# Column sums of the softmax folded by transfers and GpSimd before the transposes, and head outputs moved to later steps

## The edit

After a unit's last accumulation, four transfers move psumw, 128 x 1024, into a tile fold of 128 x 4 x 256: columns m*256 to m*256+255 of all 128 rows go to partitions 32m to 32m+31, four rows side by side in each. At step 5 of the next unit GpSimd adds the four to one in two operations; at step 6 TensorE transposes two 128 x 128 tiles; at step 7 VectorE sums groups of 32 in one reduction from PSUM. The eight transposes and eight accumulating copies of ScalarE go. Head output matmuls of a pair run at steps 5 to 20 and 23 to 36 (that is, to step 4 of the next pair; in the last pair to step 31) instead of 0 to 12 and 15 to 31; the value weights are transposed and multiplied at steps 10, 21 and 22 instead of 6, 13 and 14. In the first pair the banks of the down weights are transposed before those of gate and up. VectorE's accumulation is as before, the first tile of each unit a plain product.

```diff
-    CSTEP, CEV = 3, (3, 5)
-    T_AT, M0_AT, M1_AT = 6, 13, 14
-    T_EV, M0_EV, M1_EV = 7, 14, 15
+    FOLD_AT, SUM_AT, SUM_EV = 5, 6, 7
+    T_AT, M0_AT, M1_AT = 10, 21, 22
+    T_EV, M0_EV, M1_EV = 11, 22, 23
...
-    YRANGE = [(0, M0_AT - 1), (M1_EV, STEPS - 1)]
-    YSUM = [CSTEP, 2 * QT + CSTEP]
+    YRANGE = [(5, M0_AT - 1), (M1_EV, STEPS + 4)]
+    YSUM = [QT, 3 * QT]
     def y_schedule(phase, last=False):
         t0, t1 = YRANGE[phase]
...
+        if phase and last:
+            t1 = STEPS - 1
+        total = QT * YM
+        if not phase:
+            return {t: total * (t - t0 + 1) // (t1 - t0 + 1) for t in range(t0 - 1, t1 + 1)}
+        return {t0 - 1: 0, **{t: 3 + -(-(total - 3) * (t - t0) // (t1 - t0)) for t in range(t0, t1 + 1)}}
...
+        fold = wdraw[:, :, :].rearrange("p c n -> p (c n)")[:, 0:S].rearrange("p (q n) -> p q n", n=FC)   # FC = 256
...
+            def fold_sums(n, par):          # sync engine
+                sp.wait_ge(acc_done, n * QT + QT)
...
+                sp.wait_ge(sums_mm, n)
+                for m in range(P // FR):    # FR = 32
+                    rows = psumw[:, par, m * FC:(m + 1) * FC]
+                    sp.dma_start(fold[m * FR:(m + 1) * FR, :, :], rows).then_inc(fold_in, 16)
...
+            def add_folds(n):               # GpSimd
+                pool.wait_ge(fold_in, n * (16 * P // FR) + 16 * P // FR)
+                nc.gpsimd.tensor_tensor(fold[:, 0:2, :], fold[:, 0:2, :], fold[:, 2:4, :], ALU.add)\
+                  .then_inc(fold_add, 1)
+                pool.wait_ge(fold_add, n + 1)
+                nc.gpsimd.tensor_tensor(fold[:, 0, :], fold[:, 0, :], fold[:, 1, :], ALU.add).then_inc(fold_done, 1)
...
+                    if t % QT == FOLD_AT and not (first and t < QT):
+                        add_folds(p * UNITS + t // QT - 1)
+                    for wrap, phase, tile in y_scales(t, first, last):
+                        y_add(y_count(p - wrap, phase) + tile, tile, 1 - phase)
+                        if last and phase and not wrap:
+                            residual(tile)
...
-            def sum_rows(n, unit, half):    # ScalarE
-                act.wait_ge(sums_mm, n)
-                for i in range(QT // 2):
-                    at = half * (QT // 2) + i
-                    tile = misc[:, i * P:(i + 1) * P]
-                    last = nc.scalar.activation(tile, tile, ACT.Copy, accum_out=colsum[:, unit, at:at + 1])
-                last.then_inc(sums_done, 1)
...
+            def run_sums(p, j, ffn=0):      # TensorE
+                n = sums_count(p, j)
+                pe.wait_ge(fold_done, n)
...
-                for i in range(QT // 2):
-                    at = half * (QT // 2) + i
-                    last = nc.tensor.transpose(misc[:, i * P:(i + 1) * P],
-                                               psumw[:, j % 2, at * P:(at + 1) * P], ident[:, :])
+                for i in range(FC // P):
+                    last = nc.tensor.transpose(misc[:, i * P:(i + 1) * P], fold[:, 0, i * P:(i + 1) * P],
+                                               ident[:, :])
                 last.then_inc(sums_mm, 1)
...
+            def sum_rows(n, unit):          # VectorE
+                dve.wait_ge(sums_mm, n)
+                nc.vector.tensor_reduce(colsum[:, unit, :].rearrange("p (m h) -> p h m", h=FC // P),
+                                        misc[:, 0:FC].rearrange("p (h m r) -> p h m r", h=FC // P, r=FR),
+                                        AX.X, ALU.add).then_inc(sums_done, 1)
...
                 if i == YP + 1:             # TensorE, after the last pair
-                    run_sums(PAIRS - 1, UNITS - 1, 0)
                     pe.wait_ge(hT_lo, (NB + 1) * DC)
                     gate_up(0, (0,))
-                    run_sums(PAIRS - 1, UNITS - 1, 1)
+                    run_sums(PAIRS - 1, UNITS - 1)
```

More of the change, by code:

```diff
@@ L46, in adaln_block @@
     HID = wq_gate_d.shape[0]
+    FR = 32
     SCALE = float(DH) ** -0.5
     DC = D // P
+    FC = S * FR // P
     QT = S // P
@@ L84, in y_schedule @@
         t0, t1 = YRANGE[phase]
[L85 to L95, removed]
@@ L96, in y_schedule @@
-        return done
+        if phase and last:
[4 more added lines that the diff above has]
+        return {t0 - 1: 0, **{t: 3 + -(-(total - 3) * (t - t0) // (t1 - t0)) for t in range(t0, t1 + 1)}}
     YDONE = [y_schedule(phase) for phase in range(2)]
     YDONE_LAST = [y_schedule(phase, True) for phase in range(2)]
[L101 to L107, removed]
@@ L109, in y_scales, with y_matmuls @@
-    def y_scales(t, last=False):
+    def y_matmuls(t, first=False, last=False):
+        work = []
+        for wrap, phase in ((1, 1), (0, 0), (0, 1)):
+            done = (YDONE_LAST if last and not wrap else YDONE)[phase]
+            u = t + wrap * STEPS
+            if u in done and u - 1 in done and not (first and (wrap or not phase)):
+                work.append((wrap, phase, range(done[u - 1], done[u])))
+        return work
+    def y_scales(t, first=False, last=False):
         tiles = []
-        for phase in range(2):
+        for wrap, phase in ((1, 1), (0, 0), (0, 1)):
+            done = (YDONE_LAST if last and not wrap else YDONE)[phase]
@@ L113, in y_scales @@
             for i in range(QT):
[L114 to L117, removed]
+                at = min(u for u, n in done.items() if n >= (i + 1) * YM)
+                at = max(at + 1, YSUM[phase] + (1 if i == 1 else 0))
+                if at == t + wrap * STEPS and not (first and (wrap or not phase)):
+                    tiles.append((wrap, phase, i))
@@ L118, in y_scales @@
         return tiles
-    assert y_scales(STEPS) == y_scales(STEPS, True) == [(1, QT - 1)]
+    assert [w for t in range(STEPS, 2 * STEPS) for w in y_scales(t, last=True) if not w[0]] == [(0, 1, QT - 1)]
     ctx = ExitStack()
@@ L222, in adaln_block @@
             "score_mm", "max_done", "exp_done", "rz_done", "acc_done"))
-        sums_mm, sums_done = sem("sums_mm"), sem("sums_done")
+        fold_in, fold_add, fold_done, sums_mm, sums_done = (sem(n) for n in (
+            "fold_in", "fold_add", "fold_done", "sums_mm", "sums_done"))
         wvo_mm, wvo_hi, wvo_lo = sem("wvo_mm"), sem("wvo_hi"), sem("wvo_lo")
@@ L242, in y_count, with sums_count @@
             return p * 2 * QT + (0 if phase else -QT)
-        def sums_count(p, j, half):
-            return p * (2 * UNITS) + 2 * j + half + 1
+        def sums_count(p, j):
+            return p * UNITS + j + 1
         def xn_of(m, n):
@@ L261, in proj_at @@
             return (t + 1) // QT + 1, (t + 1) % QT // 2, (t + 1) % 2
-        ffn_banks = [("gu", c, s, min(4, GU - s)) for c in range(DC) for s in range(0, GU, 4)]
-        ffn_banks += [("dn", k, min(2, HF - k), P) for k in range(0, HF, 2)] + [("dn", HF, 1, P)]
-        FFN_AT = dict(enumerate((4, 6, 7, 9, 11, 12, 14, 16, 22, 24)))
+        ffn_banks = [("dn", k, min(2, HF - k), P) for k in range(0, HF, 2)] + [("dn", HF, 1, P)]
+        FFN_DN = len(ffn_banks)
+        ffn_banks += [("gu", c, s, min(4, GU - s)) for c in range(DC) for s in range(0, GU, 4)]
+        FFN_AT = dict(enumerate((4, 6, 7, 8, 9, 11, 12, 16, 18, 20)))
         FFN_OF = {t: k for k, t in FFN_AT.items()}
-        FFN_Y = 2 * -(-GU // 4)
+        FFN_Y = 6
         GATE_AT = (3, 5)
@@ L289, in ffn_views @@
                 _, c, s, n = bank
-                return P, n * P, wguh[:, c, s * P:(s + n) * P], wgul[:, c, s * P:(s + n) * P]
+                return P, n * P, wguh[:, c, s * P:(s + n) * P], P, wgul[:, c, s * P:(s + n) * P]
             _, k, n, rows = bank
-            return (rows, n * D, wdh[0:rows, k:k + n, :].rearrange("p k d -> p (k d)"),
-                    wdl[0:HR if k == HF else P, k:k + n, :].rearrange("p k d -> p (k d)"))
+            low = HR if k == HF else P
+            return (rows, n * D, wdh[0:rows, k:k + n, :].rearrange("p k d -> p (k d)"), low,
+                    wdl[0:low, k:k + n, :].rearrange("p k d -> p (k d)"))
         qkv_v = w_qkv_d.rearrange("(c p) (w n) -> w p c n", p=P, w=3)
@@ L353, in _ @@
             load_wo(0)
+            def fold_sums(n, par):
+                sp.wait_ge(acc_done, n * QT + QT)
+                if isinstance(n, int) and n == 0:
+                    sp.wait_ge(ffnw_mm, FFN_DN)
+                sp.wait_ge(sums_mm, n)
+                for m in range(P // FR):
+                    rows = psumw[:, par, m * FC:(m + 1) * FC]
+                    sp.dma_start(fold[m * FR:(m + 1) * FR, :, :], rows).then_inc(fold_in, 16)
             def next_pair(p):
@@ L361, in next_pair, with pair @@
                 load_wo(p + 1)
-            with sp.Fori(0, PAIRS - 1) as p:
-                next_pair(p)
+            def pair(p, first, last):
+                if not first:
+                    fold_sums(p * UNITS - 1, 1)
+                if not last:
+                    next_pair(p)
+                for j in range(UNITS - 1):
+                    fold_sums(p * UNITS + j, j % 2)
```

(70 more changed lines are left out.)

## What the kernel has to compute

```python
mod = (silu(c) @ wmod).reshape(2, 6, 1, 256)          # sa, ca, ga, sb, cb, gb
ga, gb = (2 * (g >= 0) - 1) * maximum(abs(g), 0.25)   # for each gate
h = layernorm(x) * (1 + ca) + sa
q, k, v = split(h @ w_qkv)                            # 16 heads of 128
probs = softmax(q @ k.T / sqrt(128), axis=-1)         # 1024 x 1024 per head and batch
x = x + ga * ((probs @ v) @ w_o)
h = layernorm(x) * (1 + cb) + sb
x = x + gb * down(silu(gate(h)) * up(h))              # 256 -> 704 -> 256
```

## The kernel as it stood

| | before |
|---|---|
| median of 3 runs | 907.82 us (906.55 to 909.78) |
| profiled execution, its own time | 909.46 us |
| its span | 907.6 us |
| TensorE busy | 876.4 us (97%) |
| VectorE busy | 766.7 us (84%) |
| ScalarE busy | 694.3 us (76%) |
| GpSimd busy | 546.2 us (60%) |
| mean granted TensorE clock | 0.996 |

### One profiled run, no edit

The page is one execution under the profiler, slowest core; times in us unless marked ns, Lnnn a source line. Parts: engine busy times, 40 slices in busy tenths (PEclk is TensorE's granted clock), DMA queues, the critical chain, the costliest instruction groups (busy, mean ns, idle before and its releaser), DMA issues. The chain is left out here.

```text
span 907.6 us, 13997 instructions
## 1 busy us (share of the span) xinstructions
PE 876.4 (97%) x4138; PEld 722.0 (80%) x4138; DVE 766.7 (84%) x1013; ACT 694.3 (76%) x1678; POOL 546.2 (60%) x468
## 2 busy tenths in 40 slices
PE   5989999999999999999999999999999998899998
PEld 4768888888888888788888888878888776678887
DVE  4899898989888988988898889888988997978555
ACT  3788888888888888888888888878788787563342
POOL 2557665766585757566757565756676587752222
PEclk9999999999999999999999999999999999999999
DMA  9010001000100001000100010001000000000001
GB/s 276 21 47 12 1 1 36 13 1 1 35 12 0 0 9 38 0 0 1 46 0 0 2 46 0 0 1 46 0 0 0 1 1 0 1 1 7 19 23 47
DMA packets 18568, 16.99 MB, mean 19 GB/s; under 512 B 3536, under 2 KB 17744, under 8 KB 18512
## 3 DMA queue, kind: packets, MB, share of 16 engines
q1 hardware_dynamic: 18512, 16.40, 5.8%
HBM read 14.30 MB, written 2.10 MB: 18 GB/s over the span
## 5 line engine op out<-in xcount | busy, mean ns | idle before, releaser
L766 PE MATMUL score<-qk 128*128 128x512 f32 x1536 | 404.6, 399 | 9.9 <-POOL qk L398 5.9
L1082 DVE TENSOR_REDUCE nmax<-score 128x1 f32<-128x1024 f32 x256 | 311.7, 1218 | 84.7 <-PE score L766 81.9
L766 PEld LDWEIGHTS score<-qk 128*128 128x128 f32 x1536 | 281.3, 189 | 74.0 <-ACT prob L632 9.4
L632 ACT ACTIVATE prob<-score,nmax 128x1024 f32<-128x1024 f32 x256 | 283.7, 1108 | 55.5 <-DVE nmax L1082 54.8
L1093 DVE SCALAR_TENSOR_TENSOR psumw<-prob,rz,psumw 128x1024 f32<-128x1024 f32 x224 | 315.3, 1408 | 0.2
L398 POOL TENSOR_TENSOR qk<-praw,qk 128x512 fp32r<-128x512 f32 x124 | 196.4, 1584 | 190.6 <-ACT qk L533 190.6
L410 POOL TENSOR_TENSOR attn<-attn,ysc 128x256 f32<-128x256 f32 x248 | 239.7, 969 | 69.0 <-ACT ysc L560 59.2
L530 ACT ACTIVATE praw<-proj 128x512 f32<-128x512 f32 x126 | 75.6, 600 | 63.9 <-PE proj L735 62.1
L560 ACT ACTIVATE ysc<-ybank,colsum 128x256 f32<-128x256 f32 x242 | 100.5, 469 | 10.2 <-POOL attn L410 7.7
L735 PE MATMUL proj<-hTh,wqkh 128*128 128x512 f32 x252 | 99.7, 395 | 0.2 <-ACT praw L530 0.2
L735 PE MATMUL proj<-hTh,wqkl 128*128 128x512 f32 x252 | 98.8, 392 | 0.0
(11 more groups left out here) (160 smaller groups left out, 1052.2 us busy)
## 6 DMA issues: line engine op xcount, KB each, us to landing
wraw<-in_L_attn_w_qkv SPq DMA_DIRECT2D x24, 256.0 KB, 2.9
x<-in_L_attn_x SPq DMA_DIRECT2D x4, 512.0 KB, 7.8
woraw<-in_L_attn_w_o SPq DMA_DIRECT2D x8, 256.0 KB, 2.6
out<-attn SPq DMA_DIRECT2D x16, 128.0 KB, 1.7
prob<-in_L_wmod SPq DMA_DIRECT2D x2, 512.0 KB, 6.7
wdraw<-in_L_ffn_wq_down SPq DMA_DIRECT2D x1, 704.0 KB, 4.5
attn<-in_L_ffn_wq_gate SPq DMA_DIRECT2D x1, 640.0 KB, 8.2
attn<-in_L_ffn_wq_up SPq DMA_DIRECT2D x1, 640.0 KB, 5.5
```

The source lines that it names most:

```text
L632: nc.scalar.activation(prob[:, t % 4, :], score[t % 2][:, :, :], ACT.Exp, bias=nmax[:, t % 4:t % 4 + 1], scale=1.0, accum_out=zsum[:, t % ...
L766: last = nc.tensor.matmul(score[buf][:, h, :], st[:, tile], mov[:, h * BANK:(h + 1) * BANK], start=n == 0, stop=n == 2)
L1082: nc.vector.tensor_reduce(nmax[:, t % 4:t % 4 + 1], score[t % 2][:, :, :], AX.XY, ALU.max, negate=True).then_inc(max_done, 1)
```

## Timing with the edit

New time over old: 1.0242, so slower.

The changed kernel takes 931.64 us (median of 4 runs, 928.85 to 932.44) against 908.80 us of the kernel before: 1.0242 times, 95% interval 1.0209 to 1.0274. It is slower by 2.4%.

The account below looks back on a forecast made before the run. TensorE was taken to bound the steady pairs, 99.78 us busy of 100. From 907.8 us, less 18.5 for transposes, plus 11 for waits and 4 for the end, came about 904; predicted 903 us, range 891 to 914.

Parts of the forecast that it names:

- six transposes less save 0.66 us a unit: Steady pairs: six of eight transposes leave TensorE, about 0.11 us each; 18 to 19 us over about 28 saturated units.
- GpSimd's chain gives back 0.4 us a unit: Unit boundary: split, fold, two adds, split end about 0.4 us after TensorE arrives; some 11 us over 28 units.
- No lowered clock: Steady pairs: TensorE was taken at full granted clock, with no term for a slower one.
- The end of the last pair: Eight head output tiles in nine steps: GpSimd's backlog costs 5 to 8 us, less 2 to 4 from filled TensorE gaps.
- The strongest way to the other side: Waits at each unit's boundary reach 0.8 us (22 us) and the end costs 8 us, giving about 919 us.

## Afterwards

### Why the prediction was wrong

It forecast 903 us, in a range of 891 to 914; the kernel took 931.64, against 908.80 before. The main cause of the outcome: GpSimd's two adds stand in the middle of the chain from a unit's sums to TensorE, and with them left out the kernel took 893.9 us, 37.7 us less than with them (34.6 by the profiled spans) and 1.4% faster than before the change. The second cause is the new schedule, which costs 7.6 us by itself (914.83 us with the old sums, against 907.26).

- **TensorE bounds the steady pairs, and six transposes less save 0.66 us a unit.** The mechanism was right and the size a little small. Without the adds a pair took 90.8 us against 94.0, 0.8 us a unit, with TensorE 99.84 of 100 us busy.
- **GpSimd's chain gives back 0.4 us a unit, at the next unit's first scores.** This is the step that failed, by size and by place. In the six steady pairs the adds cost 27.9 us (572.5 us with them, 544.6 without), 1.2 us a unit. The 0.4 us stood there without its terms. The adds were costed at 2.55 us by operations of the same width; they took 2.98 (1.38 and 1.60). The chain also took a split of 2.35 us instead of 1.57 and, once a pair, transfers that were late. So TensorE arrived first not at the unit's boundary but two steps earlier, at the two transposes themselves, whose slack was not worked out: start to start, gaps of 2.3 us once a pair, 0.8 to 1.05 us at another unit and 0.6 us at a third. The waits at the transposes came to 18.9 us in six pairs; those ahead of scores, where the wait had been forecast, to 5.1 us, 0.2 us a unit, against 3.3 us before the change.
- **The transfers stand in the chain but have no term in the sum.** They needed one. In a pair's first unit they were issued behind four weight loads, and they landed 0.86 us after GpSimd was free. With their issue moved ahead of the loads the kernel took 924.17 us, 7.5 less. For the last unit the kernel without residual operations shows their length: 5.4 us from the first issue to GpSimd's add, which waited 4.86 us for them. The part after the last pair lost 5.8 us; in it TensorE stood still 2.73 us for the adds behind these transfers and 1.51 us for the head output scaled by the sums. With the adds left out 3.8 of the 5.8 us went.
- **No lowered clock.** The sum had TensorE at full clock. After the 2.3 us gaps it ran at 1.2 GHz for 3.4 us in three of six steady pairs, 1.9 us each, and once more behind the last unit's sums. With the transfers issued first and the gap at 1.04 us none followed in the steady pairs.
- **The end of the last pair, 5 to 8 us for the residuals on GpSimd less 2 to 4 that head outputs fill.** The mechanism was right: VectorE waited 5.29 us for the fourth residual. The last pair grew by 4.9 us (3.1 us with the new schedule and the old sums), and without the residual operations it took 91.6 us, against 91.9 before the change with them in it. What was missed is the path of the last unit's sums after it.
- **The strongest way to the other side**, 0.8 us at every unit's boundary and 8 us at the end, gave 919 us. It had the right engine, but neither the transposes' wait, the transfers nor the clock in it.

A rival explanation, that GpSimd and the transfers slow VectorE (its accumulation went from 1390 to 1474 ns) and VectorE then sets the pace, does not explain the loss: without the adds the accumulation still took 1446 ns and the kernel was the fastest of all, and with the transfers issued first the accumulation was slower than in the changed kernel (1508 against 1468 ns, from 130 us on) while the kernel gained 7.5 us. TensorE's waits and the half clock give 26.7 of the 27.9 us that the adds cost in the steady pairs. The rival is not dead either: with one of the two adds left in, the transposes waited only 0.3 us a pair, yet a pair took 92.9 us, 2.1 more than with none, with the accumulation at 1549 ns. About half of that lies in waits of the next unit's first scores for GpSimd's split; whether a slower VectorE is behind them stays open. Open too is where the schedule's 7.6 us lie, of which the traces show 3.0.

### What to carry to other kernels

When work moves from a full engine to one with slack, walk the chain handoff by handoff to each place where the full engine will ask for the result, the nearest first, with the durations that the helper engine shows when its neighbours are busy. Look also at the stream that issues the transfers: a transfer behind a wait and four loads is late whatever its own length. And where a schedule is squeezed at a program's end, add up what each tile brings to every engine, since there nothing later absorbs a backlog.

### What the runs showed of the hardware

GpSimd's times depend on what runs beside it: the add of 128 x 256 took 0.72 us at the end of the kernel, where VectorE ran no accumulation, and 1.60 on average in the steady pairs; VectorE's accumulation took from 1.27 to 2.38 us in the changed kernel. The spacing of starts bears the spans out: behind the add at 172.77 us GpSimd's next operation starts 1.70 us later. The Trainium skill, "SBUF — State Buffer", section "Who interferes with whom", says that a VectorE instruction with two inputs in SBUF contends with a GpSimd instruction that reads SBUF. The two durations above agree with that; no run here took away the contention alone.

TensorE's clock fell to 1.2 GHz after standstills as short as 1.95 us by the wait's record (1.89 us in the kernel before, at 788.2), for 3.4 us, but not after each of them: three of the six equal gaps had no lowered clock behind them. Behind the standstill of 5.90 us the lowered stretch was 6.8 us long.
